# Gate and up products of five FFN units placed beside the last 20 exponentials of attention

**Trace summary.** One profiled execution on the slowest core, in us unless ns is written; L12 is line 12 of the kernel. 1 busy time (PEld: TensorE's weight loads), 2 busy tenths in 40 slices (PEclk: granted clock), 3 DMA queues, 4 the chain that ended last, 5 costly groups with the idle time before them and its releaser, 6 DMA issues.

```text
span 902.4 us, 13877 instructions
## 1 busy us (share of the span) xinstructions
PE 750.4 (83%) x5252; PEld 477.4 (53%) x5252; DVE 614.5 (68%) x1112; ACT 520.0 (58%) x689; POOL 387.3 (43%) x422
## 2 busy tenths in 40 slices
PE   2766787777767778878788998799999999999993
PEld 1443333333323323233257776687778788778882
DVE  5798877999979999998325774767855554452211
ACT  1465668677887578888973545545424434433332
POOL 3005487008700322000024756548558566656763
PEclk9898769899989799999999999999999999999997
DMA  4000101000000000100000100041011011011000
GB/s 104 1 1 3 47 1 48 1 2 1 25 24 1 1 1 1 47 2 1 1 1 1 46 24 24 1 164 46 25 53 65 1 48 47 24 48 47 24 0 23
DMA packets 18417, 23.21 MB, mean 26 GB/s; under 512 B 2960, under 2 KB 16784, under 8 KB 17328
## 3 DMA queue, kind: packets, MB, share of 16 engines
q1 hardware_dynamic: 18352, 22.34, 7.5%
HBM read 20.17 MB, written 2.16 MB: 25 GB/s over the span
## 4 chain that ended last, share of the span: by engine, by line
PE 48%; DVE 30%; ACT 11%; issue 6%; POOL 3%; SPq 1%; DMA 0%; ACTq 0%; POOLq 0%; DVEq 0%
DVE pmax L778 17%; ACT pexp L865 5%; PE pair L1489 5%; PE pair L1491 5%; PE pair L1490 5%; PE pair L1452 4%; PE pair L993 4%; PE pair L1453 4%; PE pair L1454 4%; PE pair L975 3%; PE tail L1012 2%; PE pair L1483 2%; PE pair L1484 2%; DVE pmax L773 1%; PE tail L1522 1%
## 5 line engine op out<-in xcount | busy, mean ns | idle before, releaser
L778 DVE TENSOR_REDUCE pmax<-pair 128x2 f32<-128x1024 f32 (+2 forms) x290 | 304.3, 1098 | 34.8 <-PE pair L975 21.1
L865 ACT ACTIVATE pexp<-pair 128x1024 bf16<-128x1024 f32 x273 | 272.7, 1022 | 74.6 <-PE pair L999 37.3
L1326 DVE TENSOR_TENSOR act<-act,pair 128x512 f32<-128x512 f32 x96 | 65.8, 685 | 183.0 <-ACT act L1239 182.7
L1170 POOL TENSOR_TENSOR hid<-act,hid 128x512 fp32r<-128x512 f32 x96 | 125.3, 1306 | 127.4 <-ACT hid L1211 127.4
L993 PE MATMUL pair<-qmt,kz 64*128 64x512 bf16 (+3 forms) x640 | 120.4, 376 | 44.0 <-DVE pmax L778 35.8
L975 PE MATMUL pair<-kz,qt 64*128 64x512 bf16 (+3 forms) x640 | 123.6, 388 | 33.2 <-ACT pexp L865 17.7
L1211 ACT ACTIVATE hid<-act 128x512 fp32r<-128x512 f32 x96 | 60.5, 630 | 142.7 <-POOL act L1199 118.3
L1199 POOL TENSOR_TENSOR act<-act,wb 128x512 f32<-128x512 f32 x64 | 88.2, 1379 | 47.0 <-DVE act L1326 47.0
L665 POOL TENSOR_TENSOR sdb<-veb,half 128x4 bf16<-128x4 bf16 x12 | 12.3, 1024 | 223.1 <-DVE veb L709 223.1
L1239 ACT ACTIVATE act<-pair 128x512 f32<-128x512 f32 x96 | 56.9, 593 | 69.2 <-PE pair L1491 40.0
L993 PEld LDWEIGHTS pair<-qmt,kz 64*128 64x128 bf16 x640 | 35.8, 95 | 110.2 <-issue 96.2
(11 more groups left out here) (206 smaller groups left out, 1413.1 us busy)
## 6 DMA issues: line engine op xcount, KB each, us to landing
wb<-router_rows SPq DMA_DIRECT2D x8, 1024.0 KB, 4.7
stage<-in_wg SPq DMA_DIRECT2D x8, 256.0 KB, 2.6
stage<-in_wu SPq DMA_DIRECT2D x8, 256.0 KB, 2.9
stage<-in_wd SPq DMA_DIRECT2D x8, 256.0 KB, 5.1
out_x<-x SPq DMA_DIRECT2D x4, 512.0 KB, 2.9
x<-in_x SPq DMA_DIRECT2D x4, 256.0 KB, 3.2
stage<-in_w1t SPq DMA_DIRECT2D x2, 512.0 KB, 3.9
stage<-in_w3t SPq DMA_DIRECT2D x2, 512.0 KB, 3.8
```

Of the source, the lines that this page charges most:

```text
L778: ins = nc.vector.tensor_reduce(pmax[s % 2][:, R * t + pr:R * t + pr + 3:2, c], ps[:, :, at:at + w], AX.X, ALU.max)
L865: nc.scalar.activation(pexp[n % PEXP][:, :, 0:w], pair[score_no[it] % 3][:, :, 0:w], ACT.Exp, scale=DH ** -0.5).then_inc(S["exp_done"], 1)
L1170: g.tensor_tensor(hid[n % 3][1][:], act_s[n % 3][:], hid[n % 3][0][:].bitcast(F32), ALU.subtract).then_inc(S["lo_done"], 1)
```

**Timings so far.**

| what | value |
|---|---|
| time, median of 3 (lowest to highest) | 906.14 us (903.21 to 906.6) |
| the profiled execution: time, span | 904.9 us, 902.4 us |
| TensorE busy | 750.4 us (83%) |
| VectorE busy | 614.5 us (68%) |
| ScalarE busy | 520.0 us (58%) |
| GpSimd busy | 387.3 us (43%) |
| last exponentials end, first FFN matmul begins | 459.3 us, 459.48 us |
| TensorE busy in 470 to 480 us | 7.59 us, granted clock 0.85 |
| TensorE busy in 480 to 510 us | 30.00 us |

**Computes.**

```python
# layer 1: 16 query heads, 4 key heads, head width 16, causal, bfloat16
attn = jnp.einsum('bikgd,bjkd->bkgij', qg, k) * D ** (-0.5)
attn = jnp.where(causal, attn, jnp.finfo(dt).min)
p = jax.nn.softmax(attn.astype(jnp.float32), axis=-1).astype(dt)
out = jnp.einsum('bkgij,bjkd->bikgd', p, v).reshape(b, t, H * D) @ Wo
# layer 2: W1, W3 are 1024 x 256, W2 is 256 x 1024, float32
hidden = jax.nn.silu(x @ W1.T) * (x @ W3.T)
out = fwht(hidden) @ W2.T
```

**Patch.** The gate and up products of units 0 to 4 of the first FFN's block 0 ("fg", 40 matmuls) are issued by TensorE during stage 15, two behind each of 20 exponentials, into the PSUM pair that held the last max tile. VectorE copies each finished half to SBUF ("fcopy"), from where silu and the product read it later. The exponentials left take turns in the other two pairs. Layernorm, transposes and the copy of FFN block 1 move into stage 15 as well, and leave the list behind the gate. In `plan2`, TensorE's "pegu" items now stand apart from the "gu" items of the other engines: units 5 and 6 are computed at once, and units 7 on as before.

```diff
+NF = 5
 def attention_plan():
+    pieces = [[("fg", u, m, c)] + [("fcopy", u, m)] * c for u in range(NF) for m in range(2) for c in range(KC)]
+        if s == NS - 1:
+            at(9, ("ln_stats", ("ffn", 1)))
+            at(12, ("ln_apply", ("ffn", 1)))
+            at(15, ("x1T", 1))
             plan.append(("exp", s, i))
+            if issued == len(maxima) and pieces:
+                plan.extend(pieces.pop(0))
 def ffn_plan():
-    chains.append([1, [([it], 1) for it in LAST_BLOCK] + [([("gate",)], 1)] + rows(1)])
+    chains.append([1, [([it], 1) for it in LAST_BLOCK] + [([("gate",)], 1)]])
     for n in range(NU + 2):
+        if n < 2:
+            plan.append(("pegu", NF + n))
+        elif NF + 2 <= n < NU:
+            plan.append(("pegu", n))
 def sandwich_kernel(nc, a, out):
-    score_no = {it: i for i, it in enumerate(scores)}
+    tail_from = max(i for i, it in enumerate(scores) if it[0] == "max") + 1
+    fpair = (tail_from - 1) % 3
+    for i, it in enumerate(scores):
+        home[it] = i % 3 if i < tail_from else (tail_from + (i - tail_from) % 2) % 3
+        ahead[it] = next((x for x in reversed(scores[:i]) if home[x] == home[it]), None)
+        late = cst("late", [P, 6, KC * B], F32)
+        raw = [late[:, u, :].rearrange("p (m n) -> p m n", m=2) for u in range(NF)]
 # VectorE
+                elif kind == "fcopy":
+                    u, m = it[1:]
+                    dve.wait_ge(S["fg_full"], 2 * u + m + 1)
+                    nc.vector.tensor_copy(raw[u][:, m, :], pair[fpair][:, m, :]).then_inc(S["raw_done"], 1)
+                elif it == ("x1T", 1):
+                    dve.wait_ge(S["misc_full"], misc_no[it] + 1)
+                    nc.vector.tensor_copy(X[1][:], misc_bf).then_inc(S["misc_drained"], 1)
 # TensorE, attention
+                elif kind == "fg":
+                    u, m, c = it[1:]
+                    if c == 0 and u:
+                        pe.wait_ge(S["raw_done"], 2 * (u - 1) + m + 1)
+                    elif c == 0 and m == 0:
+                        pe.wait_ge(S["max_read"], len(max_no))
+                        pe.wait_ge(S["misc_drained"], misc_no[("x1T", 0)] + 1)
+                    ps = pair[fpair][:, m, :]
+                    whi, wlo = (w[:, c, P * u:P * (u + 1)] for w in w13[m])
+                    mm(ps, whi, X[0][:, c, :], start=(c == 0), stop=False)
+                    mx = mm(ps, wlo, X[0][:, c, :], start=False, stop=(c == KC - 1))
 # ScalarE and VectorE, FFN
+                    gate = raw[n][:, 0, :] if n < NF else pair[n % 2][:, 0, :]
+                    up = raw[n][:, 1, :] if n < NF else pair[n % 2][:, 1, :]
 # TensorE, FFN
-                if kind == "gu":
+                if kind == "pegu":
-                    if n >= 2:
+                    if n >= NF + 2:
                         pe.wait_ge(S["mul_done"], n - 1)
```

More of the change, by code:

```diff
@@ L237, in attention_plan @@
                         plan.append(("o_evac", s - 1))
+    assert not pieces
     return plan + waiting + [("o_evac", NS - 1)]
@@ L367, in sandwich_kernel @@
     scores = [x for x in plan1 if x[0] in ("max", "exp")]
-    score_no = {it: i for i, it in enumerate(scores)}
+    home, ahead = {}, {}
+    tail_from = max(i for i, it in enumerate(scores) if it[0] == "max") + 1
[3 more added lines that the diff above has]
+        ahead[it] = next((x for x in reversed(scores[:i]) if home[x] == home[it]), None)
     end_no = index_of(plan1, ("max_end",))
@@ L459, in sandwich_kernel @@
         mask_k = sb(r2, "mask_k", [P, P], BF16)
-        wo = sb(r2, "wo", [P, KC, D], BF16)
         kz = sb(r2, "kz", [P, G, 2, T], BF16)
@@ L474, in sandwich_kernel @@
         att = [sb(r2, f"att{i}", [P, TB, D], BF16) for i in range(2)]
+        wo = sb(r2, "wo", [P, KC, D], BF16)
         attT = sb(r2, "attT", [P, KC, B], BF16)
@@ L495, in sandwich_kernel @@
                 "gu_full silu_done mul_done scaled hi_done lo_done down_done "
-                "acc_evac back_full back_drained "
+                "fg_full raw_done acc_evac back_full back_drained "
                 "stats_ready rstd_ready normed tok_ready added "
@@ L729, in layernorm_bf @@
             if it[0] == "ln_stats":
-                if what == "ffn" and b == 0:
-                    dve.wait_ge(S["x1_ready"], 1)
+                if what == "ffn":
+                    dve.wait_ge(S["x1_ready"], b + 1)
                 if what == "in":
@@ L745, in layernorm_bf @@
                     dve.wait_ge(S["misc_full"], misc_no[("x1T", 0) if b else ("xT", NB - 1)] + 1)
+                elif what == "ffn" and b == 2:
+                    dve.wait_ge(S["misc_full"], misc_no[("x1T", 1)] + 1)
                 elif what == "ffn":
@@ L768, in vector_stage1 @@
                     pieces = max_tiles(s)[i]
-                    ps = pair[score_no[it] % 3]
+                    ps = pair[home[it]]
                     dve.wait_ge(S["max_full"], max_no[it] + 1)
@@ L822, in scalar_stage1 @@
                 kind = it[0]
-                if it == ("qT", 0):
+                if it in (("qT", 0), ("x1T", 1)):
                     continue
@@ L864, in scalar_stage1 @@
                         act.wait_ge(S["pv_done"], pv_of[n - PEXP] + 1)
-                    nc.scalar.activation(pexp[n % PEXP][:, :, 0:w], pair[score_no[it] % 3][:, :, 0:w], ACT.Exp,
+                    nc.scalar.activation(pexp[n % PEXP][:, :, 0:w], pair[home[it]][:, :, 0:w], ACT.Exp,
                                          scale=DH ** -0.5).then_inc(S["exp_done"], 1)
@@ L897, in score_pair @@
             def score_pair(it):
-                k = score_no[it]
-                if k >= 3:
-                    was = scores[k - 3]
+                was = ahead[it]
+                if was:
                     if was[0] == "max":
@@ L905, in score_pair @@
                         pe.wait_ge(S["exp_done"], exp_no[was] + 1)
-                return pair[k % 3]
+                return pair[home[it]]
             def misc_turn(it):
@@ L1039, in tensor_stage1 @@
                 elif kind == "x1T":
-                    pe.wait_ge(S["xn_ready"], NB + 1)
+                    pe.wait_ge(S["xn_ready"], NB + it[1] + 1)
                     for c in range(KC):
@@ L1045, in tensor_stage1 @@
                     m.then_inc(S["misc_full"], 1)
+                elif kind == "fg":
[9 more added lines that the diff above has]
+                    mx = mm(ps, wlo, X[0][:, c, :], start=False, stop=(c == KC - 1))
+                    if c == KC - 1:
+                        mx.then_inc(S["fg_full"], 1)
                 elif kind == "w2T":
@@ L1062, in sandwich_kernel @@
         sb(r3, "kept_wm", [P, 2 * KC * D], F32)
-        X0 = sb(r3, "X0", [P, KC, B], F32R)
+        X0, X1 = (sb(r3, f"X{i}", [P, KC, B], F32R) for i in range(2))
         act_s = [sb(r3, f"act{i}", [P, B], F32) for i in range(3)]
         hid = [[sb(r3, f"hid{j}_{i}", [P, B], F32R) for i in range(2)] for j in range(3)]
-        X = [X0] + [sb(r3, f"X{i}", [P, KC, B], F32R) for i in range(1, 6)]
+        X = [X0, X1] + [sb(r3, f"X{i}", [P, KC, B], F32R) for i in range(2, 6)]
         wgu = [[sb(r3, f"w{m}_{i}", [P, E, KC, F1], F32R) for i in range(2)] for m in ("gate", "up")]
-        tok = sb(r3, "tok", [P, TB, D], F32)
-        yT = sb(r3, "yT", [P, KC, B], F32)
-        x23 = sb(r3, "x23", [P, NT, D], F32)
+        tok = late[:, 0, :].rearrange("p (t d) -> p t d", d=D)
+        yT = late[:, 1, :].rearrange("p (c n) -> p c n", c=KC)
+        x23 = late[:, 2:6, :].rearrange("p b (t d) -> p (b t) d", d=D)
         wT = sb(r3, "wT", [E, B], F32)
@@ L1133, in sync_stage2 @@
                     if b == 0:
-                        sp.wait_ge(S["gu_full"], NU0)
+                        sp.wait_ge(S["gu_full"], NU0 - NF)
                     else:
@@ L1235, in scalar_stage2 @@
                         high(n - 1)
-                    act.wait_ge(S["gu_full"], n + 1)
+                    if n < NF:
+                        act.wait_ge(S["raw_done"], 2 * n + 1)
+                    else:
+                        act.wait_ge(S["gu_full"], n + 1 - NF)
                     if n >= 3:
                         act.wait_ge(S["lo_done"], n - 2)
-                    nc.scalar.activation(act_s[n % 3][:], pair[n % 2][:, 0, :], ACT.Silu).then_inc(S["silu_done"], 1)
+                    gate = raw[n][:, 0, :] if n < NF else pair[n % 2][:, 0, :]
+                    nc.scalar.activation(act_s[n % 3][:], gate, ACT.Silu).then_inc(S["silu_done"], 1)
                 elif it == ("down", NU - 2):
@@ L1244, in scalar_stage2 @@
                     if b >= 2:
-                        act.wait_ge(S["gu_full"], C0 * (b - 1))
+                        act.wait_ge(S["gu_full"], C0 * (b - 1) - NF)
                     cp(X[b % 2][:], back_bf).then_inc(S["back_drained"], 1)
@@ L1251, in scalar_stage2 @@
                     if b:
-                        act.wait_ge(S["gu_full"], NU0 + UB * (b - 1))
+                        act.wait_ge(S["gu_full"], NU0 + UB * (b - 1) - NF)
```

(16 more changed lines are left out.)

**Estimate beforehand.** ScalarE was taken to pace the last exponentials, TensorE the stretch after attention, except at the gate. Loss 5.2 us (3.4, 1.4, 0.4) and gain 5.2 us (3.6, 1.2, 0.4) cancel: 906 us, range 900.5 to 911.

**After the run.** Run time went up by 0.64%.

The changed kernel takes 909.65 us (median of 12 runs, 906.63 to 912.93), the kernel before in the same comparison 905.32 us (12 runs, 900.94 to 907.09). The ratio is 1.0064, with a 95% interval of 1.0043 to 1.0086: slower by 5.8 us (3.9 to 7.8). It is worked out from the single runs and is not the quotient of the medians, which are 4.3 us apart. Single executions of one kernel scatter by several microseconds with the granted clock of TensorE, so the two profiles are compared stretch by stretch and not by their spans.

A forecast was written before the change was run, and what follows sets the result against it.

The forecast's parts named there:

- a loss of 5.2 us in the tail of attention: Last exponentials: 3.4 us for 17 longer turns, 1.4 us for three with masks, about 0.4 us for block 1's moved transposes.
- a gain of 5.2 us behind it: After attention: about 3.6 us of products leave the work behind the gate, gate 1.2 us sooner, transposes save 0.4 us.
- 0.45 us for two products: TensorE's turn beside each exponential: two products add 0.45 us to 0.66 us, making 1.11 us, 0.2 us longer.
- its rival: TensorE's turns in the tail: changing tile kinds exposes about 0.1 us of weight load each; slower, 910 us, chance 0.18.
- The other half of that rival: VectorE in the tail: the extra layernorm holds the transposes for 1 to 2 us; same 910 us, slower chance 0.18.
- the third PSUM pair was not missed: Last exponentials: two PSUM pairs instead of three cost nothing, since P·V already waits for the exponential freeing the pair.
- moving five units wins the time of two: Behind the gate: only units 5 and 6 now run ahead, so about 3.6 us of the 9.1 us are won.
- The forecast for this stretch, 4.0 us: Stretch behind the gate: about 3.6 us of products leave it, and the moved transposes save 0.4 us.
- the gate should come about 1.2 us sooner: From attention's end to the gate: about 1.2 us shorter because ScalarE's silu no longer waits for products.

**Why the change made the kernel slower, and where the forecast failed.**

The forecast was 906 us, a loss of 5.2 us in the tail of attention against a gain of 5.2 us behind it. Measured was 5.8 us slower; in the traces the tail (from the last max tile read to the end of attention) lost 8.3 us, and 3.4 us were won behind it. So 3.1 us of the miss lie in the loss and 1.8 us in the gain.

**The main cause: the two products beside each exponential make TensorE, and no longer ScalarE, the engine that sets the pace, at 1.31 us per turn (one exponential, its scores and its P·V) in place of 0.92 us.** With the products alone left out, and all else of the change kept, the tail of attention took 24.34 us in place of 32.10 us, and the kernel as long as the one before (ratio 0.9995, 0.9964 to 1.0025).

**The step that failed, a mis-sized term: 0.45 us for two products.** The forecast added them to 0.66 us of scores and P·V and came to a turn of 1.11 us. The 0.45 us were read from a steady run of FFN matmuls, which start 0.23 us apart because each weight load runs under the matmul ahead of it. Between the half-height score tiles and the narrow P·V tiles a visit of two products costs 0.66 us. With four products in a row the inner ones cost 0.23 us again and the visit kept its 0.2 us, so the extra is paid per visit, not per product. 17 turns without a mask at 0.39 us (6.6 us), three with masks (4.27 us after, 2.98 us before, so 1.3 us), and the moved transposes (0.55 us) give 8.5 us, beside 8.3 us measured. That the extra is weight load which nothing covers is read from the load rows of the trace; no run took the loads away. The forecast named this mechanism as its rival, but at half its size (0.1 us per turn) and with a small chance, although its own figure for P·V to scores (0.33 us for two matmuls that run side by side) held the same 0.1 us already. The other half of that rival, that the layernorm moved to VectorE would hold the transposes for 1 to 2 us, did not happen: TensorE reached them without a wait. The Trainium skill ("TensorE: Matmul & The Clock Gate", section "The mechanism") says that a weight load overlaps running matmuls only when the row group differs, and also that a load into the background weight buffer may be pulled ahead of them. Row groups alone don't sort this trace: the load for all 128 rows began 0.31 us after the half-height scores (455.14 and 454.83 us), while between two full matmuls, which share their rows, it began 0.10 us after the matmul ahead of it (455.25 and 455.15 us). No run here shows which buffer a load went to.

**Right: the third PSUM pair was not missed.** With two pairs and no products, 15 exponentials took 13.65 us, to the digit as before. P·V ahead of the scores waits for the same exponential that frees the pair. With the products TensorE had no idle time in the turn, so there was no wait that a third pair could have taken away.

**Right in kind: moving five units wins the time of two.** The last attention block's chain (transposes, output product, layernorm, x1) opens a gate, a point of the list at which all engines wait, some 17.8 us behind attention. Before, the products of five units ran while it was under way. Now two run there, TensorE's wait at the gate grew from 2.41 to 7.06 us, and the stretch behind it became 3.58 us shorter. With three units moved instead of five, that stretch was as long as before (21.28 us beside 21.16 us), TensorE waited 6.68 us, and the kernel was slower by a ratio of 1.0069 (1.0042 to 1.0096). The forecast for this stretch, 4.0 us (two units and the transposes), lacks the three more matmuls at the lower clock behind the longer wait, 0.2 us each: 4.0 less 0.6 us is 3.4 us.

**Wrong, a second term: "the gate should come about 1.2 us sooner".** It came 0.17 us later. The second half of the output product did start 1.0 us sooner behind attention, at 7.37 us in place of 8.40 us. VectorE lost it again: the silu product of the units moved (silu of gate times up, on VectorE) now reads both operands from SBUF. The timeline of VectorE after, then that of GpSimd:

```profile
473.75 1.34 DVE L1374 TENSOR_TENSOR act<-act,late 128x512 f32<-128x512 f32 x1 [0.59 <-ACT act L1284]
477.54 1.37 DVE L1374 TENSOR_TENSOR act<-act,late 128x512 f32<-128x512 f32 x1 [2.44 <-ACT act L1284]
...
480.96 0.69 DVE L1374 TENSOR_TENSOR act<-act,late 128x512 f32<-128x512 f32 x1
...
482.76 2.68 DVE L737 TENSOR_SCALAR dtmp<-ybf,mvb 128x256 bf16<-128x256 bf16 x4
```

```profile
473.28 1.27 POOL L1211 TENSOR_TENSOR hid<-act,hid 128x512 fp32r<-128x512 f32 x1 [26.86 <-ACT hid L1252]
477.07 1.29 POOL L1211 TENSOR_TENSOR hid<-act,hid 128x512 fp32r<-128x512 f32 x1 [2.52 <-ACT hid L1252]
481.13 1.39 POOL L685 TENSOR_TENSOR sdb<-veb,half 128x4 bf16<-128x4 bf16 x1 [2.77 <-DVE veb L729]
482.49 2.48 POOL L1211 TENSOR_TENSOR hid<-act,hid 128x512 fp32r<-128x512 f32 x2
```

The two products that meet a GpSimd instruction under way end 0.54 and 0.55 us after it and take 1.34 and 1.37 us; the one that has begun ahead of it takes 0.69 us. In the kernel before, one operand came from PSUM, and the product took 0.69 us beside GpSimd too:

```profile
464.56 0.69 DVE L1326 TENSOR_TENSOR act<-act,pair 128x512 f32<-128x512 f32 x1 [0.97 <-ACT act L1239]
```

```profile
463.70 1.27 POOL L1170 TENSOR_TENSOR hid<-act,hid 128x512 fp32r<-128x512 f32 x1 [58.42 <-ACT hid L1211]
...
471.61 1.01 POOL L665 TENSOR_TENSOR sdb<-veb,half 128x4 bf16<-128x4 bf16 x1 [2.92 <-DVE veb L709]
```

The slow product at 477.54 us stands right ahead of the chain's layernorm. GpSimd's root behind the statistics took 1.39 us beside VectorE's product at 480.96 us in place of 1.01 us, and the layernorm's subtraction 2.68 us in place of 2.42 us. The kernel with three units moved takes one of these away, because there the product beside the root reads PSUM (VectorE's row):

```profile
474.96 0.68 DVE L1374 TENSOR_TENSOR act<-act,pair 128x512 f32<-128x512 f32 x1
```

The root, from 475.13 us, took 1.01 us again, and the gate came 17.59 us behind attention in place of 17.98 us. So about 0.4 us of the loss went with that operand; the slow product's 0.7 us and the subtraction's 0.3 us are read from the traces, not shown by a run. The Trainium skill ("SBUF — State Buffer", section "Who interferes with whom") says that only the port pair shared by VectorE and GpSimd causes contention, and that it is an exclusive lock; the ends 0.55 us behind GpSimd's agree with it.

**Open: about 1 us.** From the last max tile to the transposes of block 0 the two traces give +4.9 us, the times +5.8 us (3.9 to 7.8), which agree within the interval. Outside these marks the trace after was 1.4 us later already at the first one (435.70 and 437.06 us; the five traces of this case reach it between 434.18 and 437.06 us). It loses 1.2 us more between 544 and 560 us, where TensorE, after a wait of 4.29 us (4.28 us before), ran longer at the lower clock: 0.50 granted from 550 to 555 us and 0.86 to 560 us, where before only 545 to 550 us fell, to 0.66. From the transposes behind this wait to the next ones it took 8.49 us before and 9.66 us after; without the early products, with the same code here, 8.33 us, with four products in a row 9.35 us, with three units moved 9.60 us. With one trace of each, whether this belongs to the early products or to the single executions is not settled.

**What to carry to other kernels.**

An idle gap on TensorE inside an alternation of tiled matmuls is worth less than it looks: full matmuls put into it paid 0.2 us per visit on top of 0.23 us each, and the turn of 0.92 us had about 0.26 us to spare (0.20 us of it as idle time in the trace) for 0.66 us of work. Fill such gaps in few visits, and only as far as they reach. Before moving work out of a stretch, ask what releases its end: here a chain through other engines did, so three of five units moved only turned into a longer wait. With the products left out altogether, which is the best they could do, the kernel was not measurably faster (ratio 0.9995, 0.9964 to 1.0025).

**What the runs showed of the hardware.**

- Two or four full matmuls (512 columns) between half-height and narrow tiles paid about 0.1 us at either end of a visit: 0.33 us between starts where the steady run has 0.23 us. In the load rows the weights behind a change of tile begin to load 0.31 to 0.33 us after the matmul ahead, and 0.10 us after it between two full matmuls.
- The same VectorE product took 0.69 us with one operand in PSUM or with GpSimd idle at its start, and 1.34 to 1.37 us with both in SBUF behind a GpSimd instruction of 1.27 to 1.29 us.
- The kernel before alone took from 900.39 us (granted clock 0.955 over the span) to 911.92 us (0.937) in 28 runs on one chip. A difference of half a per cent needs many runs, or the trace cut at common marks.
